# Nine raw weight buffers in the first layer, and three of four scale rows by broadcasting DMA from the tenth block on

### What is the reference?

```python
def _dequant(codes, scales):
    w = codes.astype(jnp.float32) - 8.0
    return w * jnp.repeat(scales, GS, axis=0)            # GS = 128
q = hidden_states @ _dequant(q_codes, q_scales)          # k and v likewise
q, k = _rope(q), _rope(k)                                # 32 heads of 128, 8 key heads
scores = jnp.einsum('bhqd,bhkd->bhqk', q, k) * scale + mask
attn = jax.nn.softmax(scores, axis=-1)
out = jnp.einsum('bhqk,bhkd->bhqd', attn, v)
return out @ _dequant(o_codes, o_scales)
...
x = x + _L0_attn_ref(_layernorm(x), ...)                 # the part that changes: SELFATT
x = x + _L0_xattn_ref(_layernorm(x), ctx, ...)           # CROSS0: plain f32 weights
x = x + _L0_ffn_ref(_layernorm(x), ...)                  # gated adapters
x = x + _L1_attn_ref(_layernorm(x), ...)                 # NARROW
x = x + _L1_xattn_ref(_layernorm(x), ctx, ...)           # CROSS1
x = x + _L1_ffn_ref(_layernorm(x), ...)
```

### Which lines change?

Blocks 0 to 17 of the stream rotate through nine raw buffers instead of five; the four added ones lie where split buffers 2 and 4 will be, in which the first split block is written when block 17 has been used. Blocks 18 to 22 go into the five old buffers, and from there on five are used in turn as before. The rows that are spread by DMA become rows 1 to 3 of each block from block 9 on (33 rows instead of 14, 47 instead of 66 by TensorE); blocks 6 to 8 get all their rows by TensorE. Eight row buffers instead of four take them, and a block's rows are issued behind the load of a block three (near the end one or two) further on, instead of ahead of the block's own load. Some small loads stand elsewhere among the block loads.

```diff
--- before.py
+++ after.py
@@ -97,8 +97,31 @@
 EARLY_ROWS = [9, 13, 19, 6 * KT]
 
 
-SPREAD_BY_DMA = [r for r in range(EARLY_ROWS[-1], KT * len(CODE_NUMBER)) if r % KT == 2]
+FIRST_SPREAD = 9
+SPREAD_BY_DMA = [r for r in range(KT * len(CODE_NUMBER)) if CODE_BLOCKS[r // KT] >= FIRST_SPREAD and r % KT > 0]
 SPREAD_BY_PE = [r for r in range(KT * len(CODE_NUMBER)) if r not in SPREAD_BY_DMA]
+
+
+EARLY_HOMES = 4
+WIDE = RAW_SLOTS + EARLY_HOMES
+NARROWED = 2 * WIDE
+
+
+def home(n):
+
+    return n % WIDE if n < NARROWED else (n - NARROWED) % RAW_SLOTS
+
+
+def before_in_home(n):
+
+    if n < NARROWED + RAW_SLOTS:
+        return n - WIDE
+    return n - RAW_SLOTS
+
+
+def times_loaded(n):
+
+    return 1 + (times_loaded(before_in_home(n)) if before_in_home(n) >= 0 else 0)
 
 
 def rows_until(n):
@@ -184,9 +207,12 @@
     def __init__(self, nc, ctx, dram):
         self.dram = dram
         self.raw = ctx.enter_context(nc.sbuf_tensor("weights_raw", [128, RAW_SLOTS, BLOCK], F32))
+        with nc.sbuf_tensor("early_buffers", [128, SPLIT_SLOTS, 2, BLOCK], F32) as early:
+            self.early_homes = [early[:, slot, part, :] for slot in (2, 4) for part in range(2)]
+            self.row_buffers = [early[:, 1, 0, t * TILE:(t + 1) * TILE] for t in range(KT)]
         self.split = ctx.enter_context(nc.sbuf_tensor("weights_split", [128, SPLIT_SLOTS, 2, BLOCK], F32R))
         self.loaded = [[ctx.enter_context(nc.semaphore(f"block_loaded{i}_{half}")) for half in range(2)]
-                       for i in range(RAW_SLOTS)]
+                       for i in range(WIDE)]
 
         def sem(name):
             return ctx.enter_context(nc.semaphore(name))
@@ -203,13 +229,15 @@
         return range(first, end)
 
     def raw_tiles(self, n, a, z):
-        return self.raw[:, n % RAW_SLOTS, a * TILE:z * TILE]
+        if home(n) >= RAW_SLOTS:
+            return self.early_homes[home(n) - RAW_SLOTS][:, a * TILE:z * TILE]
+        return self.raw[:, home(n), a * TILE:z * TILE]
 
     def split_tiles(self, n, part, a, z):
         return self.split[:, n % SPLIT_SLOTS, part, a * TILE:z * TILE]
 
     def wait_loaded(self, eng, n, half):
-        eng.wait_ge(self.loaded[n % RAW_SLOTS][half], 16 * (n // RAW_SLOTS + 1))
+        eng.wait_ge(self.loaded[home(n)][half], 16 * times_loaded(n))
 
     def load(self, sp, end):
 
@@ -217,7 +245,7 @@
             layer, kind, i = ORDER[n]
             for half in range(2):
                 a, z = KT // 2 * half, KT // 2 * (half + 1)
-                old = n - RAW_SLOTS
+                old = before_in_home(n)
                 if old in CODE_NUMBER:
                     sp.wait_ge(self.used, old + 1)
                 elif old >= 0:
@@ -228,7 +256,7 @@
                 to = self.raw_tiles(n, a, z)
                 if n in CODE_NUMBER:
                     to = to.bitcast(I32)
-                sp.dma_start(to, self.dram[layer, kind][i, :, a * TILE:z * TILE]).then_inc(self.loaded[n % RAW_SLOTS][half], 16)
+                sp.dma_start(to, self.dram[layer, kind][i, :, a * TILE:z * TILE]).then_inc(self.loaded[home(n)][half], 16)
 
     def high(self, act, end, hold=0):
 
@@ -375,7 +403,7 @@
             return same[-1] if same else 0
 
         spread_rows = [kT_step[:].rearrange("p h k -> p (h k)"), head_mask[:, 2].rearrange("p h k -> p (h k)"),
-                       bias_o[:], bias_ffn[:]]
+                       bias_o[:], bias_ffn[:]] + stream.row_buffers
 
         norm_banks = (turn0, score0)
         gate = probsT_bank[:, 0:E]
@@ -542,16 +570,22 @@
 
         @block.sync
         def _(sp):
+            def spread(n):
+                for i, r in enumerate(SPREAD_BY_DMA):
+                    if CODE_BLOCKS[r // KT] == n:
+                        if i >= len(spread_rows):
+                            sp.wait_ge(stream.dequantized, SPREAD_BY_DMA[i - len(spread_rows)] + 1)
+                        row = a["scales0"][r // SCALE_ROWS, r % SCALE_ROWS]
+                        sp.dma_start(spread_rows[i % len(spread_rows)], row.partition_broadcast(128))\
+                          .then_inc(spread_loaded[i % len(spread_rows)], 16)
+
             def load(end):
                 for n in range(stream.next["load"], end):
-                    for i, r in enumerate(SPREAD_BY_DMA):
-                        if CODE_BLOCKS[r // KT] == n:
-                            if i >= len(spread_rows):
-                                sp.wait_ge(stream.dequantized, SPREAD_BY_DMA[i - len(spread_rows)] + 1)
-                            row = a["scales0"][r // SCALE_ROWS, r % SCALE_ROWS]
-                            sp.dma_start(spread_rows[i % len(spread_rows)], row.partition_broadcast(128))\
-                              .then_inc(spread_loaded[i % len(spread_rows)], 16)
                     stream.load(sp, n + 1)
+                    if n <= NARROWED + 2:
+                        spread(n - 3)
+                    elif n <= NARROWED + 4:
+                        spread(2 * n - NARROWED - 5)
 
             sp.dma_start(ident[:], a["ident"]).then_inc(ident_loaded, 16)
             sp.dma_start(scales_raw[:, 0, :], a["scales0"][0]).then_inc(scales_loaded[0], 16)
@@ -561,13 +595,14 @@
                 sp.dma_start(to[:], a[name]).then_inc(rope_loaded, 16)
             load(RAW_SLOTS)
             sp.dma_start(causal_raw[:], a["causal"]).then_inc(causal_loaded, 16)
-            load(RAW_SLOTS + 2)
+            load(WIDE + 2)
             sp.dma_start(scales_raw[:, 1, :], a["scales0"][1]).then_inc(scales_loaded[1], 16)
-            load(RAW_SLOTS + 3)
+            load(WIDE + 5)
             for to, name in tables:
                 sp.dma_start(to[:], a[name]).then_inc(tables_loaded, 16)
-            load(2 * RAW_SLOTS + 1)
+            load(WIDE + 7)
             sp.dma_start(masked_scores[:], a["contextT"]).then_inc(context_loaded, 16)
+            load(WIDE + 8)
             sp.dma_start(small_raw[:], a["small"]).then_inc(small_loaded, 16)
             for s in range(STEPS):
                 load(NUMBER[CROSS0, "v", s])
```

### Where does the old version spend its time?

The page is one execution under the profiler, slowest core; times in us unless marked ns, Lnnn a source line. Parts: engine busy times, 40 slices in busy tenths (PEclk is TensorE's granted clock), DMA queues, the critical chain, the costliest instruction groups (busy, mean ns, idle before and its releaser), DMA issues.

```text
span 419.3 us, 6423 instructions; the slowest of 8 cores (410.8 to 419.3 us)
## 1 busy us (share of the span) xinstructions
PE 376.4 (90%) x1681; PEld 269.3 (64%) x1681; DVE 301.5 (72%) x441; ACT 238.8 (57%) x541; POOL 144.9 (35%) x111
## 2 busy tenths in 40 slices
PE   1899699999999687999999998788899989999996
PEld 1345355555565466788777887566658667787864
DVE  1488456776475697999999999575886457888733
ACT  4011244444665467887759768537384357888630
POOL 0012101111323251546235248354720086675501
PEclk9999989999999898999999999879999899999999
DMA  7999989996786999999999998742437028880000
GB/s 163 260 294 277 211 232 283 236 256 217 215 209 211 314 320 295 323 337 272 281 290 349 308 306 259 274 146 50 157 100 252 2 72 254 279 264 37 0 2 25
DMA packets 28754, 90.49 MB, mean 216 GB/s; under 512 B 4352, under 2 KB 5120, under 8 KB 28720
## 3 DMA queue, kind: packets, MB, share of 16 engines
q1 hardware_dynamic: 28720, 90.09, 72.0%
HBM read 89.81 MB, written 0.26 MB: 215 GB/s over the span
## 4 chain that ended last, share of the span: by engine, by line
PE 59%; DVE 13%; DMA 12%; issue 8%; ACT 3%; SPq 3%; DVEq 0%; POOL 0%; ACTq 0%; POOLq 0%
PE proj_bank L147 10%; PE y_bank L163 6%; DMA weights_raw<-weights_q 6%; PE proj_bank L163 6%; PE y_bank L147 5%; PE proj_bank L152 5%; DVE weights_split L260 5%; PE score_bank L753 4%; PE turn_bank L611 3%; PE y_bank L152 3%; PE outT_bank L775 3%; DMA weights_raw<-weights_k 3%; DMA weights_raw<-weights_v 3%; PE probsT_bank L611 3%; ACT weights_split L244 2%
## 5 line engine op out<-in xcount | busy, mean ns | idle before, releaser
L252 POOL TENSOR_TENSOR weights_split<-weights_raw,weights_split 128x512 fp32r<-128x512 f32 x82 | 122.6, 1509 | 118.3 <-ACT weights_split L244 118.2
L260 DVE TENSOR_TENSOR weights_split<-weights_raw,weights_split 128x512 fp32r<-128x512 f32 (+1 forms) x89 | 123.9, 1430 | 10.7 <-ACT weights_split L244 9.0
L244 ACT ACTIVATE weights_split<-weights_raw 128x1024 fp32r<-128x1024 f32 x114 | 116.0, 1053 | 27.3 <-DMA weights_raw<-weights_v 8.4
L147 PE MATMUL proj_bank<-weights_split,xT 128*128 128x512 f32 x144 | 40.6, 428 | 5.1 <-ACT xT L938 4.0
L163 PE MATMUL y_bank<-weights_raw,v_step 128*128 128x512 f32 x88 | 45.1, 614 | 0.0
L147 PE MATMUL proj_bank<-weights_split,contextT 128*128 128x512 f32 x160 | 42.7, 407 | 0.2 <-issue 0.2
L147 PE MATMUL y_bank<-weights_split,outT 128*128 128x512 f32 x144 | 37.1, 399 | 0.2 <-ACT outT L977 0.2
L1528 POOL TENSOR_TENSOR q_tok<-direct,crossed 128x512 f32<-128x512 f32 x9 | 11.8, 1306 | 71.9 <-DVE crossed L1234 71.5
L147 PEld LDWEIGHTS proj_bank<-weights_split,xT 128*128 128x128 f32 x144 | 27.9, 204 | 11.4 <-issue 6.1
L147 PEld LDWEIGHTS proj_bank<-weights_split,contextT 128*128 128x128 f32 x160 | 29.6, 190 | 8.3 <-issue 2.3
L968 ACT ACTIVATE probs<-score_bank,neg_max 128x128 f32<-128x128 f32 x74 | 26.2, 367 | 13.8 <-DVE neg_max L1276 13.7
(11 more groups left out here) (222 smaller groups left out, 657.7 us busy)
## 6 DMA issues: line engine op xcount, KB each, us to landing
weights_raw<-weights_q SPq DMA_DIRECT2D x50, 512.0 KB, 7.2
weights_raw<-weights_o SPq DMA_DIRECT2D x50, 512.0 KB, 6.6
weights_raw<-weights_k SPq DMA_DIRECT2D x24, 512.0 KB, 9.4
weights_raw<-weights_v SPq DMA_DIRECT2D x24, 512.0 KB, 9.3
head_mask<-in_position_bias SPq DMA_DIRECT2D x8, 256.0 KB, 8.9
head_mask<-in_scales SPq DMA_DIRECT2D x6, 256.0 KB, 8.2
kT_step<-in_scales SPq DMA_DIRECT2D x4, 256.0 KB, 9.2
weights_raw<-weights_moe_a SPq DMA_DIRECT2D x2, 512.0 KB, 6.1
```

What stands on the lines that cost most here:

```text
L147: pe.matmul(out, stationary(HI, kt), moving(part, kt), start=first and kt == 0 and part == HI, stop=False, skip_group_check=True)
L244: act.activation(self.split_tiles(n, HI, half * h, half * (h + 1)), self.raw_tiles(n, half * h, half * (h + 1)), ACT.Copy).then_inc(self.h ...
L252: pool.tensor_tensor(self.split_tiles(n, LO, t, t + 1), self.raw_tiles(n, t, t + 1), as_f32(self.split_tiles(n, HI, t, t + 1)), ALU.subtra ...
L260: dve.tensor_tensor(self.split_tiles(n, LO, a, z), self.raw_tiles(n, a, z), as_f32(self.split_tiles(n, HI, a, z)), ALU.subtract).then_inc( ...
```

### How fast was the old version?

| what | value |
|---|---|
| median of 3 runs | 422.73 us (421.14 to 424.42) |
| span of the profiled execution, its slowest core | 419.3 us (cores 410.8 to 419.3) |
| TensorE busy | 376.4 us, 90% |
| VectorE / ScalarE / GpSimd busy | 301.5 / 238.8 / 144.9 us |
| moved by DMA | 90.49 MB, mean 216 GB/s |
| chain that ended last | TensorE 59%, VectorE 13%, DMA 12%, issue 8% |

### Did it help?

The kernel now needs 3.7% more time.

The changed kernel takes 438.73 us (438.22 to 440.18) against 422.86 us of the kernel before (421.14 to 424.42): a ratio of 1.037, 95% interval 1.031 to 1.043. That is slower by 3.7%, beyond the predicted range of 415 to 433 us.

The account below looks back on a forecast made before the run. TensorE bounds the first layer, then the weight stream; some 9 us gained on TensorE is given back at the late loads and a little more, about 2.5 us lost in all: 425 us, range 415 to 433.

Parts of the forecast that it names:

- some 9 us earlier than before: First layer: TensorE alone, rid of 19 broadcasts and most of an early idle stretch, would reach the layer's end 9 us earlier.
- TensorE would be rid of 19 broadcasts: First layer: rows spread by DMA go from 14 to 33, saving TensorE 19 broadcasts at 0.23 us, 4.4 us.
- The early stall: Chain at 40 us: an 11.01 us load should leave it, worth most of 6.0 us of TensorE idling, 20 to 60 us.
- between level and 11 us behind: DMA at 140 us: 19 added rows take 14.9, 17.7 or 26 us, against 15.2 us of idle time to fill.
- the 1.4 us of DMA time that was feared: First layer's DMA: cost of one row if the lower mixed rate is all the rows' doing; nineteen cost 26 us.
- the two rates that it started from: DMA stream: 333 GB/s when full, and the mixed rate of 281 GB/s from 60 to 100 us.
- The loss of 2.5 us: Passage to the next layer: TensorE's gain given back and a little more, about 2.5 us lost in all.
- two loads that moved with the stream: Loads of 12.42 us at 130 us and 12.72 us at 147 us, binding the chain, would move with the weight stream.
- The strongest way to the other side: First layer: rows move at full rate, stream stays level, about 5 of 9 us stay, 417.5 us; over 1% faster 0.25.

### Why was the prediction wrong?

The main cause: from the tenth block on, VectorE dequantizes the first layer's weights with scale rows that three times in four come by a broadcasting DMA, and those rows land too late. A row took 16 to 18 us from issue to landing instead of 7 to 8, VectorE waited 34.5 us for rows where it had waited for none, and TensorE, fed by VectorE, was idle 15.8 us between 60 and 140 us, where it had been idle for none. On the slowest core the first layer's sum came 18.0 us later, at 154.9 instead of 136.9 us, and everything behind it took the same 282 us as before.

The step of the prediction that failed: it let TensorE set the pace to the end of the layer, some 9 us earlier than before, counted the added rows only as DMA time that the stream would owe at the layer's end, and so put VectorE's waits for rows inside the layer at nothing. They were 34.5 us.

The lateness has two halves of about equal size, shown by runs that change one side alone (moments of the sum as medians over the cores of one execution with a mean clock of 0.95 or more, in two of the runs only two cores, which differ by 2.5 to 2.8 us):

- The rows' own DMA time. With the kernel's five buffers as before and 33 rows instead of 14, the sum was added at 142.2 us instead of 133.4: 8.8 us, and there the weight blocks were late, 23.5 us of waits on one core, whose DMA engines were busy 0.99 and 0.96 of the time from 60 to 140 us.
- The place of the rows behind blocks prefetched ahead of need. With nine buffers and 33 rows, issuing the rows two blocks earlier and changing no byte brought the sum from 150.7 to 142.2 us, 8.5 us; this run also had four more row buffers, but without them it came at 143.2. And with nine buffers and only the old 14 rows, the sum came at 140.6 us, 7.2 us later than in the kernel before, and the kernel took 431.1 us: one row stood behind ten block loads, landed after 21.9 us, and VectorE waited 13.7 us for it.

Taken in the other order the halves are much the same: 7.2 us for nine buffers and the new places of issue with the old rows, and 10.1 us more for 33 rows.

The Trainium skill, "DMA: Bandwidth & Descriptors", section "Queues, rings and completion order", says that on each DMA engine descriptors are consumed in ring order. The traces are in line with it: in the kernel before, behind the loads of five buffers, a row landed 7 to 8 us after its issue, in the kernel after, behind those of nine and more rows, after 16 to 18 us and the first one after 21.3.

Point by point:

- TensorE would be rid of 19 broadcasts, 4.4 us: they are gone (1662 matmuls instead of 1681), but TensorE no longer set the pace where VectorE could not feed it. From 60 to 100 and from 100 to 140 us it was busy 33.55 and 30.61 us, where it had been busy for all 40.
- The early stall, a load of a block of queries that TensorE waited for at 40 us, would leave: it did. A stall for the first broadcast row took its place, 6.2 us of VectorE's time at 52 to 58 us. That row was issued 15.2 us before VectorE wanted it, nearly twice what a row took to land before, and landed 21.3 us after its issue.
- The DMA engines would reach 140 us between level and 11 us behind: up to the last block that the layer needs this was about right. That block landed 3 us later than before (125.6 against 122.2 us) and the block behind it level (130.0 against 129.8). Only then did the stream stop, as a late first layer still held the next buffer. Nor did a row cost the 1.4 us of DMA time that was feared (nearer 1.5, if a block with one row is taken at 281 GB/s and a block alone at 333, the two rates that it started from): with three rows to a block the engines moved 267/0.95 = 281 GB/s from 60 to 100 us, as much as before with one row to a block. But the sum of DMA work said only how far the stream would be at the end of the layer. It asked neither when each row lands nor in what order the queue serves it, and so could not see the waits inside the layer: bytes that are wanted late were served ahead of bytes that are wanted at once.
- The loss of 2.5 us would be made at the passage to the next layer, by two loads that moved with the stream: it was not made there. From the sum to the end took 282.3 us, before 282.4. It was made in the layer itself, and at 18 us it was seven times as large. That the kernel would get slower rather than faster was forecast for another reason than the one that held.
- The strongest way to the other side, rows that cost little more than their bytes and a stream that stays level, was priced at 417.5 us: the rows cost about that, the stream was level to 3 us behind, and the kernel was slower all the same. That shows again which step was missing.

What stays open: how much of the half put down to DMA time would go with a still earlier issue. With twelve row buffers and the rows issued two blocks earlier, VectorE still waited 21.4 us for rows on one core, with the DMA engines full, and no run had a buffer for every row. Nor was SyncE's issuing changed apart from the order. Nine small loads held it from 50.0 to 61.0 us (4.5 us in the kernel before), the two rows issued next went out only 7 to 9 us before VectorE wanted them, and no run issued the rows from another engine's queue. What share of the lateness is slow issuing is therefore not shown.

### What carries over to other kernels?

Prefetch that is made deeper fills the DMA queue with loads that nobody needs yet, and any small transfer that is needed soon then waits behind them. Give it its place by the landing time under a full queue (here 16 to 22 us), not by that of the kernel before. When a change moves work onto a shared queue, add up not only the bytes until the end of the stage but the landing time of each transfer against the moment of its use. DMA engines that idle 15 us in 120, as here before the change, are no reserve for small, urgent transfers if the same change also fills those gaps with bulk loads.

### What did the hardware show beside this?

Issuing a DMA stopped being cheap. SyncE's instruction for a row took 4.26 us at 36.66 us in the kernel after, while the DMA engines were busy 0.98 of the time (20 to 60 us); single issues of the kernel before mostly took 0.4 to 0.8. SyncE's queue rose from 3% to 12% of the chain that ended last. The Trainium skill, "DMA: Bandwidth & Descriptors", section "Issuing engines are not separate DMA queues", calls the time to initiate a DMA usually small relative to the DMA. For the median of the 16 rows into added buffers that holds: 0.99 us to issue, 15.9 us to land. For the slowest it does not: 4.26 us to issue and 17 us more to land.

TensorE's clock fell after such stalls. In the timeline of the kernel after, core 6, TensorE (the idle time before the group in brackets):

```profile
122.51 1.09 PE L646 MATMUL probsT_bank<-ident,probs 128*128 128x128 f32 x4 [4.67 <-ACT probs L1036]
123.39 3.62 PE L186 MATMUL y_bank<-early_buffers,v_step 128*128 128x512 f32 x4
...
133.07 1.88 PE L186 MATMUL y_bank<-early_buffers,v_step 128*128 128x512 f32 x4
```

After 4.67 us of idle time a group of four matmuls took 3.62 us at a granted clock of 0.50, the lower of the two levels, 1.2 GHz. Ten microseconds later four of the same shape took 1.88 us at 1.00, the upper level, 2.4 GHz. In the kernel before the granted clock was 1.00 from 60 to 140 us; in the kernel after it was 0.89 and 0.87 in the same two stretches.
